# Four-part transformer block, one core: later weight load, fp32 maxima turned on TensorE, two O^T banks, spread gate steps

## The edit

- The load of `w_raw` is issued after the rows of half 0 have landed, where before it was issued after the first projections. Copy and subtraction of a weight block both run on GpSimd; the copy was ScalarE's.
- Projections of v and of the second attention's keys are called between the first steps, and the product of the last weights at steps 33 and 34. The last split of half 1's q moves to steps 6 to 8.
- TensorE turns the float32 maxima and ScalarE (high) and VectorE (low) take the two bf16 terms from PSUM; two DMAs place them. Before, VectorE split them and TensorE turned the bf16 terms.
- v of a head is padded with zeros to 18 columns, so that two heads accumulate in one block of partitions. O^T of a sequence takes 256 columns for 512 and alternates between banks 4 and 5; it takes two transposes back for four.
- The gate chain of half 0 is spread over steps 36 to 42 and that of half 1 begins earlier; `web` has a buffer of its own, and `maxima(0)` of the second attention moves into the expert rounds.

```diff
+STEPS_K1 = (3, 5)
+STEPS_WF = (33, 34)
+STEP_REST = 6
 AV_LAG = ST_LAG + 2
...
 OT = P // GH
...
 RING = 4
...
 
             def place_maxima(b):
 
+                sp.wait_ge(negm_split, b + 1)
+                sp.dma_start(qs[MAX_ROW::TILE, b // HB, :, tok(b % HB)], negm_high[:, b % 2, :])\
+                    .then_inc(negm_in[b % 2], 16)
                 sp.wait_ge(t_evac, t_before_negm(b) + 1)
-                sp.dma_start(qs[MAX_ROW::P // 4, b // HB, :, tok(b % HB)], negm_rows[:, b % 2, :]).then_inc(negm_in[b % 2], 16)
-
-            place_rows(0, 0)
...
+                sp.dma_start(qs[MAX_ROW + P // 4::TILE, b // HB, :, tok(b % HB)], negm_low[:, b % 2, :])\
+                    .then_inc(negm_in[b % 2], 16)
+
+            for n in range(3):
+                for part in range(3):
+                    place_rows(n, part)
             place_maxima(0)
             for part in range(3):
                 place_rows(3, part)
...
-            sp.wait_ge(st_ready, NG)
             store_weights(0)
             for s in range(WEB):
                 spread(s, s, s, 0)
...
             pool.wait_ge(row_in, 16)
-            def low_w(e):
-
+            def split_w(e):
+
+                pool.wait_ge(raw_in[[e < hi for lo, hi in CHUNKS].index(True)], 16)
+                pool.tensor_copy(wh[:, e, :], w_raw[:, e, :]).then_inc(w_hi, 1)
                 pool.wait_ge(w_hi, e + 1)
                 pool.tensor_tensor(wl[:, e, :], w_raw[:, e, :], wh[:, e, :].bitcast(F32),
                                    ALU.subtract).then_inc(w_lo, 1)
 
             add_bias(0, 0)
-            add_bias(0, 1)
             for e in range(E):
-                low_w(e)
+                split_w(e)
+                if e == 1:
+                    add_bias(0, 1)
                 if e in (E - 4, E - 3):
                     add_bias(1, e - (E - 4))
...
-                second_part(2 * h + 1)
                 if h == 0:
-                    for c, (lo, hi) in enumerate(CHUNKS):
-                        act.dma_start(w_raw[:, lo:hi, :], w_big[:, lo:hi, :]).then_inc(raw_in[c], 16)
-            act.activation(identb[:, :], ident, ACT.Copy).then_inc(identb_ready, 1)
+                    second_part(1)
             act.wait_ge(gate_in, 16)
             act.activation(tg[:, :], gate_sb[:, :], ACT.Tanh).then_inc(tg_ready, 1)
+            for n in range(2):
+                act.wait_ge(rows_in[n], 16 * len(Q_PARTS))
+            for c, (lo, hi) in enumerate(CHUNKS):
+                act.dma_start(w_raw[:, lo:hi, :], w_big[:, lo:hi, :]).then_inc(raw_in[c], 16)
             def values_out(n):
...
             for step in range(STEPS):
-                if step in (6, 7):
-                    values_out(step - 4)
-                if step in (8, 9):
-                    n = step - 8
+                if step == STEP_REST + 1:
+                    second_part(3)
+                if step in STEPS_V:
+                    values_out(STEPS_V.index(step))
+                if step in STEPS_K1:
+                    keys_out(STEPS_K1.index(step))
+                if step in STEPS_WF:
+                    n = STEPS_WF.index(step)
                     act.wait_ge(wf_mm, n + 1)
-                    act.activation(wf[:, n, :], ps[:, 7, 0:D], ACT.Copy).then_inc(wf_evac, 1)
-                if step == STEP_HIGH:
-                    for e in range(E):
-                        high_w(e)
-                if step == STEP_N2 + 5:
+                    act.activation(wf[:, n, :], ps[:, 1, 0:D], ACT.Copy).then_inc(wf_evac, 1)
...
-                if step % GROUPS == 1:
+                if step % GROUPS == 0:
...
                         if b >= 2:
-                            act.wait_ge(negm_in[b % 2], 16 * (b // 2))
-                        act.activation(negm_rows[:, b % 2, :], ps[0:2 * H, 6, 0:P // 2].bitcast(BF16),
-                                       ACT.Copy).then_inc(t_evac, 1)
+                            act.wait_ge(negm_in[b % 2], 32 * (b // 2))
+                        act.activation(negm_high[:, b % 2, :], ps[0:H, 7, 0:P], ACT.Copy).then_inc(negm_split, 1)
...
                         wait(act, o_back, b - 1)
-                        act.activation(o_turned[:, b % 2, :], ps[:, 4, :], ACT.Copy).then_inc(turned_evac, 1)
+                        act.activation(o_turned[:, b % 2, :], ps[:, 4 + b % 2, 0:O_COLS],
+                                       ACT.Copy).then_inc(turned_evac, 1)
...
 
-            pe_.wait_ge(wb_in, 16)
-            project_values(0)
-            project_values(1)
-            for h in range(HALVES):
+            def project_keys(h):
+
                 pe_.matmul(ps[:, 4 + h, :], wb[:, W_K1:W_K1 + D], ctx_sb[:, half(h)], start=True,
                            stop=True).then_inc(k1_proj, 1)
...
             for step in range(STEPS):
-                if step in (5, 6):
-                    project_values(step - 3)
-                if step == 7:
-                    pe_.wait_ge(v_evac, 2)
-                    pe_.matmul(ps[:, 7, 0:D], wb[:, W_A1:W_A1 + D], wb[:, W_A2:W_A2 + D], start=True,
-                               stop=True).then_inc(wf_mm, 1)
-                if step == 8:
-                    pe_.wait_ge(wf_evac, 1)
-                    pe_.matmul(ps[:, 7, 0:D], wb[:, W_F:W_F + D], wf[:, 0, :], start=True, stop=True).then_inc(wf_mm, 1)
-                if step == STEP_N2 + 5:
+                if step == STEP_N2 + 4:
                     pe_.wait_ge(max_done, NG)
                     norm_turn(2, 0)
-                if step == STEP_N2 + 6:
+                if step == STEP_N2 + 5:
                     gate_scores(0)
-                if step == STEP_N2 + 9:
+                if step == STEP_N2 + 10:
...
+                if step in STEPS_V:
+                    if step == STEPS_V[0]:
+                        pe_.wait_ge(wb_in, 16)
+                    project_values(STEPS_V.index(step))
+                if step in STEPS_K1:
+                    project_keys(STEPS_K1.index(step))
+                if step == STEPS_WF[0]:
+                    pe_.wait_ge(max_done, NG)
+                    pe_.matmul(ps[:, 1, 0:D], wb[:, W_A1:W_A1 + D], wb[:, W_A2:W_A2 + D], start=True,
+                               stop=True).then_inc(wf_mm, 1)
+                if step == STEPS_WF[1]:
+                    pe_.wait_ge(wf_evac, 1)
+                    pe_.matmul(ps[:, 1, 0:D], wb[:, W_F:W_F + D], wf[:, 0, :], start=True, stop=True).then_inc(wf_mm, 1)
...
                     if g == 0:
-                        pe_.wait_ge(negm_in[b % 2], 16 * (b // 2 + 1))
+                        pe_.wait_ge(negm_in[b % 2], 32 * (b // 2 + 1))
...
-                        wait(pe_, turned_evac, b)
+                        wait(pe_, turned_evac, b - 1)
                     pe_.wait_ge(exp_done, j + 1)
+                    r, o = divmod(g, TILES)
                     for i in range(GH):
-                        m = pe_.matmul(ps[i * OT:i * OT + VC, 4, tok(g)], v_one[:, b * H + g * GH + i, :],
-                                       pe[:, j % RING, tok(i)], start=True, stop=True)
+                        first = (b * H + (r * GH + i) * TILES + o) * VW + (1 - o) * VC
+                        m = pe_.matmul(ps[i * OT:i * OT + VW, 4 + b % 2, tok(r)], v_one[:, first:first + VW],
+                                       pe[:, j % RING, tok(i)], start=o == 0, stop=o == 1, skip_group_check=True)
                     m.then_inc(av_done, 1)
                 if step % GROUPS == 0:
                     b = step // GROUPS - 4
                     if 0 <= b < B:
                         pe_.wait_ge(turned_evac, b + 1)
-                        wait(pe_, o_done, b)
-                        for g in range(GROUPS):
-                            m = pe_.transpose(ps[:, 5, tok(g)], o_turned[:, b % 2, tok(g)], ident)
+                        wait(pe_, x1_done, b)
+                        for r in range(O_COLS // P):
+                            m = pe_.transpose(ps[:, 6, tok(r)], o_turned[:, b % 2, tok(r)], ident)
                         m.then_inc(o_back, 1)
-                if step % GROUPS == 1:
                     b = step // GROUPS - 1
                     if 0 <= b < B:
                         if b == 0:
-                            pe_.wait_ge(identb_ready, 1)
-                            pe_.wait_ge(v_evac, 1)
-                        pe_.wait_ge(negm_ready, b + 1)
+                            pe_.wait_ge(v_evac, 2)
+                        pe_.wait_ge(max_done, GROUPS * (b + 1))
...
+                        pe_.transpose(ps[0:H, 7, 0:P], negm[:, b % 2, :], ident).then_inc(t_ready, 1)
...
                 if step % GROUPS == 3:
                     b = step // GROUPS - 4
                     if 0 <= b < B:
                         pe_.wait_ge(t_evac, t_before_o(b) + 1)
-                        if b == 0:
-                            pe_.wait_ge(wf_evac, 2)
-                        wait(pe_, x1_done, b)
-                        pe_.matmul(ps[:, 7, 0:D], o_t[:, b % 2, :], wb[:, W_O:W_O + D], start=True,
```

(164 more changed lines are left out.)

79 lines of the change are left out of this document (28 added, 51 removed).

## What the kernel has to compute

```python
x = x + tanh(g_xattn[0]) * attention16(ln(x), ctx)    # 16 heads of depth 8, softmax, output projection, biases
x = x + tanh(g_ffn[0])   * experts(ln(x))             # 16 experts
x = x + tanh(g_xattn[1]) * attention1(ln(x), ctx)     # one head of depth 128
x = x + tanh(g_ffn[1])   * tanh(ln(x) @ W.T @ A1.T @ A2 + bias)

def experts(x2):
    s = sigmoid(x2 @ Wg.T)
    # best 2 of 4 groups by their maximum, then the best 4 experts in them; their s, divided by the sum, times 2.5
    for e in range(16):
        y += ((silu(x2 @ W1[e].T + b1[e]) * (x2 @ W3[e].T + b3[e])) @ W2[e].T + b2[e]) * weight[:, e]
```

## Baseline

| what | value |
|---|---|
| time, median of 3 (lowest, highest) | 211.2 us (208.66, 212.47) |
| profiled execution, its own time | 210.32 us |
| its span | 208.5 us |
| mean granted TensorE clock | 0.872 |
| TensorE, its weight loads | 162.7 us (78%), 109.2 us (52%) |
| VectorE | 130.6 us (63%) |
| ScalarE | 101.3 us (49%) |
| GpSimd | 78.3 us (38%) |
| chain that ended last | PE 36%, DVE 33%, ACT 13%, issue 11%, POOL 3%, DMA 2% |

### One profiled run, no edit

The page is one execution under the profiler, slowest core; times in us unless marked ns, Lnnn a source line. Parts: engine busy times, 40 slices in busy tenths (PEclk is TensorE's granted clock), DMA queues, the critical chain, the costliest instruction groups (busy, mean ns, idle before and its releaser), DMA issues.

```text
span 208.5 us, 3195 instructions
## 1 busy us (share of the span) xinstructions
PE 162.7 (78%) x1032; PEld 109.2 (52%) x1032; DVE 130.6 (63%) x342; ACT 101.3 (49%) x200; POOL 78.3 (38%) x73
## 2 busy tenths in 40 slices
PE   0774839758868778787978899499999999939763
PEld 0321416424524445545556786277888877627442
DVE  2364534996956662562486567945668786776961
ACT  2323793565345564325356384344575547643421
POOL 7135300899700010000665327234656755321020
PEclk9999975997676996559999789979999999985995
DMA  5779970500000000003623333205534340000002
GB/s 160 242 196 304 368 180 2 155 8 6 0 2 5 2 5 0 0 3 95 188 78 101 101 88 94 76 4 147 141 122 137 93 142 29 3 0 0 0 17 84
DMA packets 12175, 17.61 MB, mean 84 GB/s; under 512 B 1744, under 2 KB 7008, under 8 KB 12160
## 3 DMA queue, kind: packets, MB, share of 16 engines
q1 hardware_dynamic: 11584, 14.27, 24.0%
q10 hardware_dynamic: 576, 3.15, 4.3%
HBM read 13.61 MB, written 0.59 MB: 68 GB/s over the span
## 4 chain that ended last, share of the span: by engine, by line
PE 36%; DVE 33%; ACT 13%; issue 11%; POOL 3%; DMA 2%; ACTq 1%; SPq 0%; POOLq 0%; DVEq 0%
DVE ps L991 9%; ACT hh L483 5%; PE ps L723 4%; DVE hl L983 4%; PE ps L694 4%; DVE negm L1023 4%; PE ps L637 3%; PE ps L732 3%; DVE xn L900 3%; DVE negm_parts L1033 2%; PE ps L707 2%; DVE stats L890 2%; DMA ctx_sb<-ctx_t 2%; POOL stage L406 2%; PE ps L757 2%
## 5 line engine op out<-in xcount | busy, mean ns | idle before, releaser
L406 POOL TENSOR_TENSOR stage<-stage,qs 128x512 f32<-128x512 f32 x32 | 41.1, 1287 | 58.1 <-ACT stage L489 36.1
L983 DVE TENSOR_TENSOR hl<-ps,hh 128x512 fp32r<-128x512 f32 x32 | 22.1, 690 | 21.4 <-ACT hh L483 21.2
L1023 DVE TENSOR_REDUCE negm<-ps 128x4 f32<-128x512 f32 x32 | 21.3, 685 | 15.3 <-PE ps L694 14.8
L489 ACT ACTIVATE stage<-ps,bcol 128x512 f32<-128x512 f32 x32 | 22.0, 687 | 16.8 <-PE ps L662 16.7
L483 ACT ACTIVATE hh<-ps 128x512 fp32r<-128x512 f32 x32 | 19.1, 597 | 20.7 <-DVE ps L991 20.7
L660 PE MATMUL ps<-xh,wh 128*128 128x512 f32 x64 | 27.4, 428 | 2.1 <-ACT stage L489 1.1
L510 ACT ACTIVATE pe<-ps 128x512 f32<-128x512 f32 x32 | 19.1, 597 | 20.2 <-PE ps L707 19.6
L360 POOL TENSOR_TENSOR rstd<-var_eps,minus_half 128x4 f32<-128x4 f32 (+1 forms) x10 | 8.9, 888 | 45.6 <-DVE var_eps L895 45.6
L661 PE MATMUL ps<-xl,wh 128*128 128x512 f32 x64 | 25.9, 405 | 0.0
L662 PE MATMUL ps<-xh,wl 128*128 128x512 f32 x64 | 25.9, 405 | 0.0
L991 DVE SCALAR_TENSOR_TENSOR ps<-ps,bcol,stage 128x512 f32<-128x512 f32 x32 | 24.1, 754 | 2.2 <-POOL stage L406 2.1
(11 more groups left out here) (128 smaller groups left out, 267.8 us busy)
## 6 DMA issues: line engine op xcount, KB each, us to landing
qs<-web_dram SPq DMA_DIRECT2D x32, 256.0 KB, 3.3
w_raw<-w_big ACTq DMA_DIRECT2D x4, 768.0 KB, 8.1
ks<-parts SPq DMA_DIRECT2D x12, 128.0 KB, 5.8
qs<-parts SPq DMA_DIRECT2D x12, 128.0 KB, 2.5
wb<-w_b SPq DMA_DIRECT2D x1, 528.0 KB, 6.2
x<-x SPq DMA_DIRECT2D x2, 256.0 KB, 3.6
ctx_sb<-ctx_t SPq DMA_DIRECT2D x2, 256.0 KB, 4.7
row_sb<-rows SPq DMA_DIRECT2D x1, 256.0 KB, 6.4
```

The costliest lines, as they stand in the source:

```text
L406: pool.tensor_tensor(sw[:, u % SRING, :], sw[:, u % SRING, :], web[:, u % WEB, :], ALU.mult).then_inc(sw_done, 1)
L489: act.activation(sw[:, u % SRING, :], ps[:, a_bank(u), :], ACT.Silu, bias=bcol[:, u % E, 0:1]).then_inc(s_done, 1)
L983: dve.tensor_tensor(hl[:, u % HRING, :], ps[:, c_bank(u), :], hh[:, u % HRING, :].bitcast(F32), ALU.subtract).then_inc(lo_done, 1)
L1023: m = dve.tensor_reduce(negm[:, b % 2, col:col + GH], ps[:, j % 2, :].rearrange("p (i k) -> p i k", i=GH), AX, ALU.max, negate=True)
```

## Forecast, written ahead of the run

The prediction saw no single bound but a chain through four stages, three of them changed: 4.5 (start) + 8 (attention) + 1.5 (experts) + 0.5 (tail) = 14.5 us off 211.2, so 197 us, range 191 to 204.

## Measured

Change in run time: -9.0%.

The changed kernel takes 191.12 us (median of 4 runs, 190.05 to 192.21) where the kernel before takes 211.63 us in the same series: a ratio of 0.910, 95% interval 0.896 to 0.925. That is 20.5 us less. The profiled execution has a span of 188.5 us for 208.5, so the two traces differ by 20.0 us.

A forecast was written before the change was run, and what follows sets the result against it.

The forecast's parts named there:

- The start: Up to the first scores: expected at about 21 us, 7.5 us gained; net about 4.5 us after projections move between score steps.
- Attention: Attention stage: second O^T bank, fewer transposes and no bf16 cast give 15 us by rows, counted half as 8 us.
- 7.2 for the bank: Attention: TensorE waited 7.2 us in six places for the O^T bank; a second bank takes nearly all away.
- The transposes: Attention: two transposes for four save about 0.5 us for each of eight sequences, 4 us.
- The cast: Attention: the bf16 cast of the maxima, once 4.01 us on the chain, is gone.
- The strongest way to a slower kernel: GpSimd's doubled work doubles the 32 maxima reductions (685 ns each), projections undo the start's gain: about 223 us; slower 0.03.
- GpSimd's split: GpSimd copies and subtracts 16 weight blocks, about 16 x 2 us from about 26 us, done before 65 us, off the path.
- The experts: Expert rounds: TensorE's 3.0 us wait for half 1's routing weights goes, VectorE's own work stays, so 1.5 us gained.
- The tail: End of the kernel: the maxima of the last attention leave it, 0.5 us gained.

## Looking back

### Why the prediction was right in direction and short by six microseconds

The 20.5 us have two main causes. One is the second PSUM bank for O^T: with one bank alone put back the kernel took 204.7 us for 191.1, 13.5 us more. The other is the weight load behind the rows of half 0: with the early load alone put back it took 199.6 us, 8.5 us more. Together that is 22.0 us, a little more than the whole. The bf16 split of the maxima put back cost 0.6 us, the gate chain at its old steps 0.6 us, and four transposes for two nothing (190.2 us); differences of 0.6 us are within the noise. The forecast was 197 us with a range of 191 to 204, and 191.1 lies at its lower edge.

- **The start, forecast 4.5 us less.** The prediction read the first score's late start as rows waiting behind the weight load, expected it near 21 us and gave 3 us back for projections that moved into the steps. The first score came at 18.8 us and the later stretch gave 3.3 us back, so the first S^T runs 6.6 us earlier. The mechanism was right. It was under-sized by 2 us because the page's median landing (2.5 us) was laid on an issue at 18 us, while the changed kernel also issues the last rows by 16.9 us. With the early load put back the first score ran at 27.2 us, 10.1 us after the rows were issued.
- **Attention, forecast 8 us less.** This is the step that failed, by its size. The rows of the trace added up to 15 us (7.2 for the bank, 4 for the transposes, 4 for one long cast), and the prediction halved the sum because "the engines take turns as what ends a step". The stage became 13.7 us shorter, and the make-up was another one. The bank alone accounts for all of it: with one bank the stretch from the first product to the first expert matmul took 53.8 us, as before the change (54.2), for 41.7. At a granted clock of 1.00 a sequence took 5.41 us before, 5.46 with one bank alone put back and 4.37 after. The other two, 8 us of the 15, were worth about nothing. Halving hid that one term counted nearly twice and two counted not at all.
- **Why 7.2 us of waits were worth 13.5.** The scores of the next steps stand behind the waiting product in TensorE's program, and nothing made the time up: each wait of about 1.0 us for the copy of O^T out of its bank lengthened a sequence by 1.09 us at full clock, 7.6 us in all. The rest is the clock. Between its two levels, 1.2 and 2.4 GHz, the mean grant over the stage was 0.66 with one bank and 0.80 with two, and eight matmuls of the product with v took 0.63 us in the low parts for 0.41. When three useless matmuls filled each wait, the grant rose to 0.88 and the kernel gained 7.4 us; over whole executions it was 0.82 to 0.85 without them and 0.89 to 0.93 with them, in four runs each. The Trainium skill says of this, in "TensorE: Matmul & The Clock Gate", section "What's actually happening": "the default state is throttled, and activity releases the throttle." The kernel with the filled waits agrees, with 0.88 for 0.66. The prediction had the clock of each stage before it (0.80 in attention, 0.58 in its last steps) and put no term for it into the sum.
- **The transposes, forecast 4 us of the 15.** The 0.5 us a sequence was the busy time of two transposes in the trace; with four transposes instead of two in the changed kernel a sequence took 0.22 us more at full clock, 1.8 us for eight, and the median did not rise at all (190.2 us for 191.1). The profiled execution had the higher clock, 0.97 for 0.80 in this stage, but already from before the first added transpose, so that the added work kept the clock up is not shown.
- **The cast, forecast as 4 us of the 15.** A 128x16 cast of 0.17 us took 4.00 us in the kernel before, and the chain went through it. With the split put back into the changed kernel the casts took 0.17 to 1.22 us and the kernel 191.7 us. One rare row, one cast in eight, was counted as a cost of the design. What that single cast cost the kernel before is not shown by a run of its own.
- **The strongest way to a slower kernel**, maxima reductions twice as long beside GpSimd's doubled work, did not happen: they kept their length (686 ns each for 685), the projections took back 3.3 us of the start's 9.9, and GpSimd's split was done by 57 us, as forecast before 65.
- **The experts, forecast 1.5 us less.** The 3.0 us wait for the routing weights went, and the stage stayed at 86.0 us for 86.2. The norm of half 1 was moved from behind the third expert round to behind the first, where VectorE ran into GpSimd. VectorE and GpSimd in the changed kernel, and TensorE's longest waits from 76 to 120 us (the last line):

```profile
84.23 2.49 POOL L414 TENSOR_TENSOR stage<-stage,web_sb 128x512 f32<-128x512 f32 x2
84.29 3.02 DVE L903 TENSOR_SCALAR xn<-x,mv,rstd 128x128 f32<-128x128 f32 x4 [0.46 <-POOL rstd L365]
87.23 0.68 DVE L986 TENSOR_TENSOR hl<-ps,hh 128x512 fp32r<-128x512 f32 x1
...
PE ps L664 <- DVE hl L986: 5.4, 3, 3.4
```

  The four steps that made `xn`, the result of the norm, took 3.02 us, where the same four took 1.12 us in the first norm and 1.57 us in the kernel before, and TensorE waited 3.4 us for the `hl` (the low term of h) behind them. The wait for the weights was thus exchanged for this one. That the exchange explains the stage is argued from the traces; no kernel was run with this norm back in its place.
- **The tail, forecast 0.5 us less**, took 27.7 us for 27.2. No run isolates it.

### What to carry to other kernels

On an engine whose granted clock is lower when it waits, as TensorE's was here, price a short wait that comes back every round by what stands behind it in program order and by the granted clock of the stage, not by the wait's own sum. Here 7 us of waits for one PSUM bank were worth 13.5 us, while transposes priced at 4 us were worth nothing that could be measured. And when one profiled execution has a better clock than another, look whether it had it already before the edit takes effect. Before a list of small gains is summed and halved, ask of each whether it makes the engine wait or makes it work. And look at which transfers are issued between an urgent transfer's issue and its landing: a load that TensorE needs over 50 us later held back the first score matmul by 8 us.

### What the runs showed of the hardware

- Useless matmuls in a wait made the kernel 7.4 us faster (204.7 to 197.3 us). A further 16 transposes in the changed kernel did not slow it (190.2 us for 191.1).
- The same instructions ran at different clocks in different executions: from 18.8 to about 31.8 us the mean grant was 0.80 in the changed kernel and 1.00 in the kernel with 16 added transposes, before the first of these.
- What else is in flight decides when a transfer lands: the first score ran about 2 us after the last 128 KB row transfer was issued, and 10 us after it with a 3 MB load issued on another engine's queue at the same time.
- A 128x16 cast waited 4.00 us while GpSimd ran four instructions one behind another. GpSimd in the kernel before, with the cast at 52.03 to 56.03:

```profile
51.86 1.01 POOL L391 TENSOR_TENSOR wl<-w_raw,wh 128x384 fp32r<-128x384 f32 x1
52.81 1.28 POOL L385 TENSOR_TENSOR values<-values,row_sb 128x512 f32<-128x512 f32 x1
54.03 1.97 POOL L391 TENSOR_TENSOR wl<-w_raw,wh 128x384 fp32r<-128x384 f32 x2
```

  The cast ended 0.03 us after the last of them. The Trainium skill, "SBUF — State Buffer", section "Who interferes with whom", says that a cast in its two-port mode and GpSimd exclude each other for a whole instruction. The trace agrees in that the cast ended with GpSimd's run of instructions, and shows besides that it did not get its turn between the four, which followed each other without a gap; in which mode the cast ran no view shows. Where GpSimd's split alternated copies of 0.5 us and subtractions of 1.0 us, each waiting for the one before, the longest cast took 1.22 us.
